# Layer-1 attention: two pairs of query tiles in one output bank, copied out together, and a new order of the value products and of the queries' cast

## The chip, the core and the metric

One core of a Trainium2 chip runs the whole program in one launch. The core has a matrix engine (TensorE, in the profile PE, and PEld for its weight loads), a vector engine (VectorE, DVE), a scalar engine (ScalarE, ACT), a general one (GpSimd, POOL) and a queue for transfers (SyncE, SP). Each works through its own list of instructions in order; semaphores tie the lists together. The metric is the device time of one execution in microseconds (us), lower is better.

## The reference, cut to what matters

The program is a transformer of two layers on 1024 tokens of width 256: a kernel attention and a mixture of experts, then the attention of layer 1 and a gated feed-forward. The change touches the attention of layer 1 alone:

```
q_latent = x @ wq_down ; kv_latent = x @ wkv_down          # ranks 192 and 64
q = concat(q_latent @ wq_nope, rope(q_latent @ wq_rope))   # 16 heads of 128 + 64
k = concat(kv_latent @ wk_nope, rope(kv_latent @ wk_rope))
v = kv_latent @ wv_up
scores = einsum('bthd,bshd->bhts', q, k) / sqrt(192)
probs  = softmax(where(causal, scores, min))
out    = einsum('bhts,bshd->bthd', probs, v) @ wo
```

Here b is 1 and t is 1024. The kernel folds the up-projections of keys and values into the queries and into the output weights, so a head works on latents of 64 numbers and 64 rotary ones.

## The kernel before, in words

All data stay in the core's memory. A head h of layer 1 (16 of them, h = 0 to 15, two in each pass of a loop) has a query tile and a key tile of 128 x 1024, each split into a rounded high part (`QH`, `KH`) and a rest (`QL`, `KL`); a product takes high x high, high x low and low x high. `p` is h mod 2 and picks the buffers; g = h - 1 is the head before, q = 1 - p.

The steps of a head have the following names in this document.

- **S0 to S7** (`a_scores`, L803 to L820): the scores of one tile of 128 queries with all its keys up to the diagonal. The tiles come in the `ORDER` 7, 1, 6, 0, 5, 3, 4, 2, so the number of keys is 1024, 256, 896, 128, 768, 512, 640, 384. Odd steps share one PSUM bank, even ones take turns in two pairs of banks. So S(i) waits until the exponential of S(i-2) (odd) or S(i-4) (even) has been read out.
- **max0 to max7** (`a_max`, DVE, L1015) and **exp0 to exp7** (`a_exp`, ACT, L947): the row maximum and the exponential, which writes the probabilities `PB` and their sums.
- **T0 to T9** (`a_transpose`, L836): 36 transposes of 128 x 128 in ten groups of 4 or 3 (groups 3, 4, 7 and 9 have 3), into two banks in turn. T(n) waits for lo(n-2).
- **hi0 to hi9** (`a_turned_hi`, ACT, L954) and **lo0 to lo9** (`a_turned_lo`, DVE, L1027): each group is copied out as a rounded high part and a rest.
- **V0 to V9** (`a_values`, L852 and L853): the products of a group with the values, two keys' tiles each. The groups belong to four pairs of query tiles, `PAIRS = (3, 0, 2, 1)`: V0 to V3, V4, V5 to V7, V8 and V9. Each pair accumulates into the left half (256 columns) of one PSUM bank, `O_BANK`. A pair's first V waits until the pair before it is copied out.
- **out0 to out3** (`a_out`, ACT): a pair is copied out by two copies of 64 x 256 (L962 to `QT`, L964 to `OC`, which lies in the buffer RT of the profile).
- **query cast** (`a_query_hi`, ACT, L918): `QH` of the next head, which POOL then needs for `QL` (L930). POOL also splits the keys (L925, L940) and adds and scales the output parts (`a_out_sum`, L1071 and L1075).

The order of each engine's list is written out by hand in `pe_head_1`, `act_head_1` and `dve_head_1`. The list of head h holds the end of head g as well: on PE it is S0, T5(g), S1, V2 V3(g), T6(g), S2, T7(g), S3, V4(g), T8(g), S4, T9(g), V5 V6 V7(g), T0, S5, T1, V8 V9(g), T2, S6, T3, S7, V0, V1, T4. Head 0 (`early`) leaves out what belongs to g; `pe_drain`, `act_drain` and `dve_drain` finish the last head.

Of the kernel before, what the change touches and what calls it, by code (L numbers as in the profile page):

```python
# [51 lines left out]
def build(nc, x, consts, wqkv, wo0, wr, up, down, wd, wqn, wkn, wqr, wkr, wv, wo1, rope, gu, gsus, dnw, ds, out,  # L52
          stop_after=99, dbg=None):
    ctx = ExitStack()
    with ctx:
# [68 lines left out]
        OC = RT[:].rearrange("p a b -> p (a b)")  # L124
# [16 lines left out]
        def sem(name):  # L141
            if name not in made:
                made[name] = ctx.enter_context(nc.semaphore(name))
            return made[name]
# [623 lines left out]
        S_SMALL, PT_BANKS, O_BANK = 4, (5, 6), 7  # L768
# [9 lines left out]
        def past(eng, name, value):  # L778

            if not (isinstance(value, int) and value <= 0):  # L780
                eng.wait_ge(sem(name), value)
# [21 lines left out]
        def a_scores(pe, h, p, i):  # L803
# [15 lines left out]
                last = nc.tensor.matmul(o, QL[:, p, tile(tt)], KH[:, p, n0:n1], start=False, stop=True)  # L819
            last.then_inc(sem("a_s"), 1)  # L820

        def group_parts(n):

            j, b = PAIRS[PAIR_OF[n]], BANK_OF[n]
            parts = [(k, t) for k in (2 * b, 2 * b + 1) for t in (2 * j, 2 * j + 1) if k <= t]
            return [(k, t, i * P) for i, (k, t) in enumerate(parts)]
# [4 lines left out]
        def a_transpose(pe, h, n):  # L831

            pe.wait_ge(sem("a_p"), 8 * h + READY[PAIR_OF[n]])
            past(pe, "a_pl", GROUPS * h + n - 1)
            for k, t, c in group_parts(n):
                last = nc.tensor.transpose(PS[:, PT_BANKS[n % 2], c:c + P], p_view(ORDER.index(t))[:, tile(k)], IDF[:, :])  # L836
            last.then_inc(sem("a_t"), 1)

        def a_values(pe, h, p, n):

            pair = PAIR_OF[n]
            j, b = PAIRS[pair], BANK_OF[n]
            pe.wait_ge(sem("a_pl"), GROUPS * h + n + 1)
            if b == 0:
                past(pe, "a_oc", 8 * h + 2 * pair)
            slot = n % 5
            for k in (2 * b, 2 * b + 1):
                final = k == 2 * j + 1
                c, skip = 256 * (k % 2), P if final else 0
                o = PS[:, O_BANK, skip:256]  # L850
                v = KVS[:, k, p * KVR:p * KVR + 2 * KVR]
                nc.tensor.matmul(o, v, PTH[:, slot, c:c + 256 - skip], start=(k == 0), stop=False)  # L852
                last = nc.tensor.matmul(o, v, PTL[:, slot, c:c + 256 - skip], start=False, stop=final)  # L853
            last.then_inc(sem("a_pv"), 1)

        def pe_head_1(pe, h, p, early=False):
            g, q = h - 1, 1 - p
            a_scores(pe, h, p, 0)
            if not early:
                a_transpose(pe, g, 5)  # L860
            a_scores(pe, h, p, 1)
            if not early:
                a_values(pe, g, q, 2)
                a_values(pe, g, q, 3)
                a_transpose(pe, g, 6)
            a_scores(pe, h, p, 2)
            if not early:
                a_transpose(pe, g, 7)
            a_scores(pe, h, p, 3)
            if not early:  # L870
                a_values(pe, g, q, 4)
                a_transpose(pe, g, 8)
            a_scores(pe, h, p, 4)
            if not early:
                a_transpose(pe, g, 9)
                a_values(pe, g, q, 5)
                a_values(pe, g, q, 6)
                a_values(pe, g, q, 7)
            a_transpose(pe, h, 0)
            a_scores(pe, h, p, 5)  # L880
            a_transpose(pe, h, 1)
            if not early:
                a_values(pe, g, q, 8)
                a_values(pe, g, q, 9)
            a_transpose(pe, h, 2)
            a_scores(pe, h, p, 6)
            a_transpose(pe, h, 3)
            a_scores(pe, h, p, 7)
            if early:
                pe.wait_ge(sem("kv_hi"), 2)  # L890
                pe.wait_ge(sem("kv_lo"), 1)
            a_values(pe, h, p, 0)
            a_values(pe, h, p, 1)
            a_transpose(pe, h, 4)
# [13 lines left out]
        def ring_rows(p):  # L908

            return slice(0, DR) if p == 0 else slice(DR, P)  # L910
# [42 lines left out]
            w = group_width(n)  # L953
            nc.scalar.copy(PTH[:, n % 5, 0:w], PS[:, PT_BANKS[n % 2], 0:w]).then_inc(sem("a_ph"), 1)  # L954

        def a_out(act, h, p, pair):

            act.wait_ge(sem("a_pv"), GROUPS * h + DONE[pair])
            past(act, "a_on", 2 * (h - 1) + 1 + pair // 2)
            j = PAIRS[pair]  # L960
            cols, o = slice(256 * j, 256 * j + 256), PS[:, O_BANK, 0:256]
            nc.scalar.copy(QT[ring_rows(p), bass.ds(h - p, 1), cols].rearrange("p o t -> p (o t)"), o[ring_rows(p)])\  # L962
                .then_inc(sem("a_oc"), 1)
            nc.scalar.copy(OC[ring_rows(p), cols], o[ring_rows(1 - p)]).then_inc(sem("a_oc"), 1)  # L964

        def act_head_1(act, h, p, early=False, final=False):
            g, q = h - 1, 1 - p
            if not early:
                a_turned_hi(act, g, q, 4)
                a_exp(act, g, q, 7)  # L970
                a_turned_hi(act, g, q, 5)
            a_exp(act, h, p, 0)
            if not early:
                a_turned_hi(act, g, q, 6)
                a_out(act, g, q, 0)
            a_exp(act, h, p, 1)
            if not early:
                a_turned_hi(act, g, q, 7)
            a_exp(act, h, p, 2)
            if not early:  # L980
                a_turned_hi(act, g, q, 8)
                a_out(act, g, q, 1)
            a_exp(act, h, p, 3)
            if not final:
                a_query_hi(act, h + 1, q)
            if not early:
                a_turned_hi(act, g, q, 9)
            a_exp(act, h, p, 4)
            a_turned_hi(act, h, p, 0)
            if not early:  # L990
                a_out(act, g, q, 2)
            a_turned_hi(act, h, p, 1)
            a_exp(act, h, p, 5)
            a_turned_hi(act, h, p, 2)
            if not early:
                a_out(act, g, q, 3)
            a_turned_hi(act, h, p, 3)
            a_exp(act, h, p, 6)

        def act_drain(act, h, p):  # L1000
            a_turned_hi(act, h, p, 4)
            a_exp(act, h, p, 7)
            a_turned_hi(act, h, p, 5)
            a_turned_hi(act, h, p, 6)
            a_out(act, h, p, 0)
            a_turned_hi(act, h, p, 7)
            a_turned_hi(act, h, p, 8)
            a_out(act, h, p, 1)
            a_turned_hi(act, h, p, 9)
            a_out(act, h, p, 2)  # L1010
            a_out(act, h, p, 3)

        def a_max(dve, h, p, i):
            dve.wait_ge(sem("a_s"), 8 * h + i + 1)
# [15 lines left out]
        def dve_head_1(dve, h, p, early=False):  # L1030
            g, q = h - 1, 1 - p
            if not early:
                a_turned_lo(dve, g, q, 4)
            a_max(dve, h, p, 0)
            if not early:
                a_turned_lo(dve, g, q, 5)
            a_max(dve, h, p, 1)
            if not early:
                a_turned_lo(dve, g, q, 6)
            a_max(dve, h, p, 2)  # L1040
            if not early:
                a_weights(dve, g, q)
                a_turned_lo(dve, g, q, 7)
            a_max(dve, h, p, 3)
            if not early:
                a_turned_lo(dve, g, q, 8)
            a_max(dve, h, p, 4)
            if not early:
                a_turned_lo(dve, g, q, 9)
            a_turned_lo(dve, h, p, 0)  # L1050
            a_max(dve, h, p, 5)
            a_turned_lo(dve, h, p, 1)
            a_turned_lo(dve, h, p, 2)
            a_max(dve, h, p, 6)
            a_turned_lo(dve, h, p, 3)
            a_max(dve, h, p, 7)

        def dve_drain(dve, h, p):
            for n in range(4, GROUPS):
# [2 lines left out]

        def a_out_sum(pool, h, p, part):

            pool_wait(pool, "a_oc", 8 * h + 4 + 4 * part)
            rows = ring_rows(p)
            js = slice(1, 3) if part else slice(0, 4, 3)
            o = QT[rows, bass.ds(h - p, 1), :].rearrange("p o (j b t) -> p (o j) b t", j=4, b=2)[:, js]
            c = OC[rows, :].rearrange("p (j b t) -> p j b t", j=4, b=2)[:, js]
            l = LB[rows, :].rearrange("p (t j b) -> p j b t", j=4, b=2)[:, js]  # L1070
            nc.gpsimd.tensor_tensor(c, o, c, ALU.add).then_inc(sem("a_os"), 1)  # L1071
            if part == 0:
                pool_wait(pool, "a_lb", 16 * h + 16)
            pool_wait(pool, "a_os", 2 * h + part + 1)
            nc.gpsimd.tensor_tensor(o, c, l, ALU.mult).then_inc(sem("a_on"), 1)  # L1075
# [851 lines left out]
```

## Time and profile before

| | |
|---|---|
| median of 3 runs | 866.91 us (866.45 to 867.88) |
| the profiled execution | 866.65 us, its span 864.9 us |
| granted TensorE clock, mean | 0.974 |
| PE busy | 752.6 us, 87% |
| PEld busy | 624.4 us, 72% |
| DVE busy | 620.4 us, 72% |
| ACT busy | 564.1 us, 65% |
| POOL busy | 437.1 us, 51% |
| heads of layer 1 | S0 of head 0 starts at 482.2 us, the last copy of the last head ends at 772.8 us |

The span is what the profile covers, from the first to the last instruction; the execution has 1.75 us outside it. Busy shares are averages over stages with different limits, so what this change is worth is read from the stage of the heads alone.

### The profile page before, as it was taken

To read this page: it belongs to the slowest core of one execution; us is meant where nothing else is said; L and a number is where in the kernel's file an instruction comes from. 1 tells how busy PE (TensorE), PEld (TensorE's weight loads), DVE (VectorE), ACT (ScalarE), POOL (GpSimd) and SP (SyncE) were. 2 spreads that over 40 slices of the span, in tenths; PEclk is the share of its full clock that TensorE was granted. 3 is DMA by queue.
4 is the path that set the end of the run, shared out by engine and by line. 5 is a ranking of instruction groups with operands and counts; after the bars stand their busy time and mean duration, and the time that the engine had idled before them with its cause. 6 is when DMAs were issued, how large, how long until landed. Compare 5 with 4: busy or idle time off the path is not lost.

```text
span 864.9 us, 16911 instructions
## 1 busy us (share of the span) xinstructions
PE 752.6 (87%) x5080; PEld 624.4 (72%) x5080; DVE 620.4 (72%) x1077; ACT 564.1 (65%) x1177; POOL 437.1 (51%) x469
## 2 busy tenths in 40 slices
PE   2917888889779999999889599999999999959898
PEld 1615666667557899988677488888887888849687
DVE  5496999999777978883699566666666666647663
ACT  4446888788526566644547688888888888853350
POOL 5164565656433334430489356577656766752320
PEclk9977999999999999999999899999999999999999
DMA  4006000000029200000000000000000000020001
GB/s 133 1 0 244 2 1 0 0 0 1 2 90 232 80 0 0 0 1 1 1 1 0 1 14 14 24 12 12 12 17 20 12 12 13 24 100 24 1 1 49
DMA packets 9001, 24.96 MB, mean 29 GB/s; under 512 B 3392, under 2 KB 6208, under 8 KB 8256
## 3 DMA queue, kind: packets, MB, share of 16 engines
q1 hardware_dynamic: 8960, 24.45, 9.0%
q8 instruction: 22, 0.36, 0.2%
q14 instruction: 19, 0.16, 0.1%
HBM read 23.33 MB, written 1.11 MB: 28 GB/s over the span
## 4 chain that ended last, share of the span: by engine, by line
PE 58%; DVE 16%; ACT 13%; issue 9%; POOL 2%; DMA 1%; ACTq 1%; DVEq 0%; SPq 0%; POOLq 0%
PE PS L151 8%; PE PS L152 7%; PE PS L153 7%; PE PS L836 4%; PE PS L852 3%; PE PS L819 3%; PE PS L298 3%; PE PS L853 3%; PE PS L814 3%; PE PS L815 3%; ACT PB L947 2%; DVE AL L375 2%; ACT PTH L954 2%; PE PS L302 2%; PE PS L561 2%
## 5 line engine op out<-in xcount | busy, mean ns | idle before, releaser
L1027 DVE TENSOR_TENSOR PTL<-PS,PTH 128x512 fp32r<-128x512 f32 (+1 forms) x160 | 101.3, 633 | 89.3 <-ACT PTH L954 88.6
L947 ACT ACTIVATE PB<-PS,NM 128x1024 f32<-128x1024 f32 (+7 forms) x128 | 95.3, 744 | 16.0 <-DVE NM L1015 14.2
L954 ACT CAST PTH<-PS 128x512 fp32r<-128x512 f32 (+1 forms) x160 | 86.7, 542 | 28.8 <-PE PS L836 28.0
L1015 DVE TENSOR_REDUCE NM<-PS 128x1 f32<-128x1024 f32 (+7 forms) x128 | 95.8, 749 | 11.4 <-PE PS L819 11.4
L350 ACT ACTIVATE AT<-PS 128x512 f32<-128x512 f32 (+1 forms) x160 | 86.2, 589 | 12.8 <-PE PS L264 12.7
L836 PE MATMUL PS<-IDF,PB 128*128 128x128 f32 x576 | 90.7, 276 | 2.2 <-DVE PTL L1027 2.2
L814 PE MATMUL PS<-KH,QH 128*128 128x512 f32 (+1 forms) x192 | 76.0, 396 | 14.3 <-ACT PB L947 7.4
L852 PE MATMUL PS<-PTH,KVS 128*128 128x256 f32 x320 | 79.6, 282 | 10.1 <-ACT RT L964 6.6
L819 PE MATMUL PS<-KH,QL 128*128 128x512 f32 (+1 forms) x192 | 76.1, 396 | 0.0
L349 ACT ACTIVATE AH<-PS 128x512 fp32r<-128x512 f32 (+1 forms) x112 | 65.1, 582 | 16.8 <-PE PS L264 16.7
L853 PE MATMUL PS<-PTL,KVS 128*128 128x256 f32 x320 | 75.6, 281 | 0.0
L375 DVE TENSOR_TENSOR AL<-AT,AH 128x512 fp32r<-128x512 f32 (+1 forms) x80 | 71.2, 891 | 4.9 <-POOL AH L366 3.6
L852 PEld LDWEIGHTS PS<-PTH,KVS 128*128 128x128 f32 x320 | 60.6, 189 | 16.4 <-ACT RT L964 7.2
L930 POOL TENSOR_TENSOR QL<-QT,QH 128x512 fp32r<-128x512 f32 x30 | 37.7, 1278 | 68.7 <-ACT QH L918 68.7
L360 POOL TENSOR_TENSOR AL<-AT,AH 128x512 fp32r<-128x512 f32 x32 | 43.1, 1346 | 55.2 <-ACT AT L350 55.2
L302 PE MATMUL PS<-AH,VRS 128*49 128x256 f32 x224 | 53.1, 276 | 18.9 <-DVE AL L375 11.5
L836 PEld LDWEIGHTS PS<-IDF,PB 128*128 128x128 f32 x576 | 65.0, 140 | 5.3 <-issue 2.8
L815 PE MATMUL PS<-KL,QH 128*128 128x512 f32 (+1 forms) x192 | 66.6, 347 | 0.0
L534 DVE SCALAR_TENSOR_TENSOR X<-PS,CMB,X 128x256 f32<-128x256 f32 x160 | 65.3, 474 | 0.0
L853 PEld LDWEIGHTS PS<-PTL,KVS 128*128 128x128 f32 x320 | 60.7, 190 | 0.0
L1075 POOL TENSOR_TENSOR QT<-RT,LB 64x512 f32 (+1 forms) x32 | 52.1, 1630 | 12.0 <-DMA LB<-l_rows 6.3
L814 PEld LDWEIGHTS PS<-KH,QH 128*128 128x128 f32 x192 | 36.6, 191 | 21.0 <-ACT PB L947 11.2
(287 smaller groups left out, 2247.5 us busy)
## 6 DMA issues: line engine op xcount, KB each, us to landing
LB<-l_rows SPq DMA_DIRECT2D x16, 256.0 KB, 3.5
WO<-in_wo SPq DMA_DIRECT2D x1, 3072.0 KB, 29.5
UP<-in_up SPq DMA_DIRECT2D x1, 2560.0 KB, 8.8
DOWN<-in_down SPq DMA_DIRECT2D x1, 2560.0 KB, 14.6
WQN<-in_wqn SPq DMA_DIRECT2D x1, 1536.0 KB, 6.7
WV<-in_wv SPq DMA_DIRECT2D x1, 1536.0 KB, 14.8
GU<-in_gu SPq DMA_DIRECT2D x1, 1536.0 KB, 7.2
X<-in_x SPq DMA_DIRECT2D x2, 512.0 KB, 3.9
```

The lines of the kernel that those rows point to most:

```text
L350: nc.scalar.activation(AT[g][:, cols], bank, ACT.Square).then_inc(sem("l0_sq"), 1)
L375: nc.vector.tensor_tensor(ATL[g][:, cols], AT[g][:, cols], f(AHI[g][:, cols]), ALU.subtract)\
L814: nc.tensor.matmul(o, QH[:, p, tile(tt)], KH[:, p, n0:n1], start=True, stop=False)
L815: nc.tensor.matmul(o, QH[:, p, tile(tt)], KL[:, p, n0:n1], start=False, stop=False)
L819: last = nc.tensor.matmul(o, QL[:, p, tile(tt)], KH[:, p, n0:n1], start=False, stop=True)
L836: last = nc.tensor.transpose(PS[:, PT_BANKS[n % 2], c:c + P], p_view(ORDER.index(t))[:, tile(k)], IDF[:, :])
L852: nc.tensor.matmul(o, v, PTH[:, slot, c:c + 256 - skip], start=(k == 0), stop=False)
L853: last = nc.tensor.matmul(o, v, PTL[:, slot, c:c + 256 - skip], start=False, stop=final)
L947: nc.scalar.activation(p_view(i), s_view(i), ACT.Exp, bias=stat(NM, p, i), accum_out=stat(LS, p, i))\
L954: nc.scalar.copy(PTH[:, n % 5, 0:w], PS[:, PT_BANKS[n % 2], 0:w]).then_inc(sem("a_ph"), 1)
L1015: nc.vector.tensor_reduce(stat(NM, p, i), s_view(i), axis=AX.X, op=ALU.max, negate=True).then_inc(sem("a_m"), 1)
L1027: nc.vector.tensor_tensor(PTL[:, slot, 0:w], PS[:, PT_BANKS[n % 2], 0:w], f(PTH[:, slot, 0:w]), ALU.subtract)\
```

## The change

The two pairs 3 and 0 now share the output bank, one in each half, and so do the pairs 2 and 1. An evacuation (out) takes both halves with two copies of 64 x 512, so there are out0 and out1 for a head in place of out0 to out3. Only V0 and V5 wait for an evacuation. In PE's list V4 moves ahead of T6 and S2, and T9 behind V7; behind T1 now come V8, V9, S6, T2, S7, T3, V0, V1, T4. On ACT the query cast moves from behind exp3 to the head of the list (behind exp7 of g), exp1 directly behind exp0, out0 behind hi6, out1 behind exp5, exp6 ahead of hi3. On DVE the reciprocal moves up behind max1, max5 goes ahead of lo0, and max6 and max7 one place up.

```diff
+        OUT_COLS = (slice(0, 4, 3), slice(1, 3))
+        OUT_SIDE = [int(PAIRS[i] > PAIRS[i ^ 1]) for i in range(4)]
...
             pe.wait_ge(sem("a_pl"), GROUPS * h + n + 1)
-            if b == 0:
-                past(pe, "a_oc", 8 * h + 2 * pair)
+            if b == 0 and pair % 2 == 0:
+                past(pe, "a_oc", 4 * h + pair)
...
-                o = PS[:, O_BANK, skip:256]
+                o = PS[:, O_BANK, 256 * OUT_SIDE[pair] + skip:256 * OUT_SIDE[pair] + 256]
...
                 a_values(pe, g, q, 2)
                 a_values(pe, g, q, 3)
+                a_values(pe, g, q, 4)
                 a_transpose(pe, g, 6)
...
             if not early:
-                a_values(pe, g, q, 4)
                 a_transpose(pe, g, 8)
             a_scores(pe, h, p, 4)
             if not early:
-                a_transpose(pe, g, 9)
                 a_values(pe, g, q, 5)
                 a_values(pe, g, q, 6)
                 a_values(pe, g, q, 7)
+                a_transpose(pe, g, 9)
...
+            a_scores(pe, h, p, 6)
             a_transpose(pe, h, 2)
-            a_scores(pe, h, p, 6)
-            a_transpose(pe, h, 3)
             a_scores(pe, h, p, 7)
...
+            a_transpose(pe, h, 3)
             a_values(pe, h, p, 0)
...
-            cols, o = slice(256 * j, 256 * j + 256), PS[:, O_BANK, 0:256]
-            nc.scalar.copy(QT[ring_rows(p), bass.ds(h - p, 1), cols].rearrange("p o t -> p (o t)"), o[ring_rows(p)])\
-                .then_inc(sem("a_oc"), 1)
-            nc.scalar.copy(OC[ring_rows(p), cols], o[ring_rows(1 - p)]).then_inc(sem("a_oc"), 1)
+            r, o = ring_rows(p), PS[:, O_BANK, :].rearrange("p (j t) -> p j t", j=2)
+            main = QT[r, bass.ds(h - p, 1), :].rearrange("p o (j t) -> p (o j) t", j=4)
+            nc.scalar.copy(main[:, OUT_COLS[part]], o[r]).then_inc(sem("a_oc"), 1)
+            corr = OC[r, :].rearrange("p (j t) -> p j t", j=4)
+            nc.scalar.copy(corr[:, OUT_COLS[part]], o[ring_rows(1 - p)]).then_inc(sem("a_oc"), 1)
...
                 a_turned_hi(act, g, q, 4)
                 a_exp(act, g, q, 7)
+            if not final:
+                a_query_hi(act, h + 1, q)
+            if not early:
                 a_turned_hi(act, g, q, 5)
             a_exp(act, h, p, 0)
+            a_exp(act, h, p, 1)
             if not early:
                 a_turned_hi(act, g, q, 6)
                 a_out(act, g, q, 0)
-            a_exp(act, h, p, 1)
-            if not early:
                 a_turned_hi(act, g, q, 7)
...
             a_exp(act, h, p, 5)
+            if not early:
+                a_out(act, g, q, 1)
             a_turned_hi(act, h, p, 2)
-            if not early:
-                a_out(act, g, q, 3)
+            a_exp(act, h, p, 6)
             a_turned_hi(act, h, p, 3)
-            a_exp(act, h, p, 6)
```

## Rows read from the trace of the kernel before

**Rows 1.** Waits from 500 to 760 us: total us, times, longest us

```profile
POOL QL L930 <- ACT QH L918: 64.2, 14, 7.6
...
PEld PS L814 <- ACT PB L947: 9.8, 15, 0.8
...
PEld PS L852 <- ACT RT L964: 7.2, 14, 0.8
```

**Rows 2.** Two heads as windows: us, busy us (instructions) of PE, PEld, DVE, ACT, POOL, clock, DMA

```profile
585.60:603.50 17.90, 16.77 (x123) 14.48 (x122) 11.66 (x20) 15.31 (x35) 11.88 (x10) 1.00 0.06 15
603.50:621.00 17.50, 16.69 (x124) 14.49 (x122) 11.59 (x19) 14.90 (x35) 11.82 (x10) 1.00 0.05 15
```

**Rows 3.** PE in one head: start us, us, line, operation [idle before <- releaser]

```profile
585.62 0.47 PE L814 MATMUL PS<-KH,QH 128*128 128x512 f32 x1
...
590.83 0.49 PE L836 MATMUL PS<-IDF,PB 128*128 128x128 f32 x3
591.86 0.33 PE L814 MATMUL PS<-KH,QH 128*128 128x128 f32 x1 [0.54 <-ACT PB L947]
...
594.41 0.49 PE L836 MATMUL PS<-IDF,PB 128*128 128x128 f32 x3
594.86 0.39 PE L852 MATMUL PS<-PTH,KVS 128*128 128x256 f32 x1
...
597.62 0.60 PE L836 MATMUL PS<-IDF,PB 128*128 128x128 f32 x4
598.81 0.39 PE L852 MATMUL PS<-PTH,KVS 128*128 128x256 f32 x1 [0.59 <-ACT RT L964]
...
599.79 0.63 PE L836 MATMUL PS<-IDF,PB 128*128 128x128 f32 x4
600.17 0.48 PE L814 MATMUL PS<-KH,QH 128*128 128x512 f32 x1
...
603.26 0.49 PE L836 MATMUL PS<-IDF,PB 128*128 128x128 f32 x3
603.51 0.47 PE L814 MATMUL PS<-KH,QH 128*128 128x512 f32 x1
```

**Rows 4.** ACT in the same head and the start of the next

```profile
590.46 0.37 ACT L962 COPY QT<-PS 64x256 f32 x1
...
591.24 0.47 ACT L947 ACTIVATE PB<-PS,NM 128x256 f32<-128x256 f32 x1
...
595.19 1.04 ACT L918 CAST QH<-QT 128x1024 fp32r x1
...
596.50 0.92 ACT L947 ACTIVATE PB<-PS,NM 128x768 f32<-128x768 f32 x1
...
603.79 0.48 ACT L954 CAST PTH<-PS 128x384 fp32r<-128x384 f32 x1 [0.30 <-PE PS L836]
...
605.74 0.59 ACT L954 CAST PTH<-PS 128x512 fp32r<-128x512 f32 x1 [0.90 <-PE PS L836]
```

**Rows 5.** ACT ahead of the heads: copies of 512 columns from PSUM

```profile
470.46 2.54 ACT L754 ACTIVATE QT<-PS 64x512 f32<-64x512 f32 x4 [0.73 <-PE PS L743]
...
479.88 1.07 ACT L760 COPY KT<-PS 128x512 f32<-128x512 f32 x2
```

**Rows 6.** DVE in the same head

```profile
594.06 0.69 DVE L1027 TENSOR_TENSOR PTL<-PS,PTH 128x512 fp32r<-128x512 f32 x1 [1.09 <-ACT PTH L954]
594.67 0.94 DVE L1015 TENSOR_REDUCE NM<-PS 128x1 f32<-128x768 f32 x1
...
596.64 0.56 DVE L1027 TENSOR_TENSOR PTL<-PS,PTH 128x384 fp32r<-128x384 f32 x1 [1.03 <-ACT PTH L954]
```

**Rows 7.** PE: T2 of head 0, S0 of head 1, T4 and T5 of head 15

```profile
493.65 0.63 PE L836 MATMUL PS<-IDF,PB 128*128 128x128 f32 x4 [1.67 <-DVE PTL L1027]
...
497.37 0.47 PE L814 MATMUL PS<-KH,QH 128*128 128x512 f32 x1
...
761.81 0.93 PE L836 MATMUL PS<-IDF,PB 128*128 128x128 f32 x7
```

More of the change, by code:

```diff
@@ L954, in a_turned_hi, with a_out @@
             nc.scalar.copy(PTH[:, n % 5, 0:w], PS[:, PT_BANKS[n % 2], 0:w]).then_inc(sem("a_ph"), 1)
[L956 to L960, printed above, removed]
-            cols, o = slice(256 * j, 256 * j + 256), PS[:, O_BANK, 0:256]
-            nc.scalar.copy(QT[ring_rows(p), bass.ds(h - p, 1), cols].rearrange("p o t -> p (o t)"), o[ring_rows(p)])\
-                .then_inc(sem("a_oc"), 1)
-            nc.scalar.copy(OC[ring_rows(p), cols], o[ring_rows(1 - p)]).then_inc(sem("a_oc"), 1)
+        def a_out(act, h, p, part):
+            act.wait_ge(sem("a_pv"), GROUPS * h + DONE[2 * part + 1])
+            past(act, "a_on", 2 * (h - 1) + 1 + part)
+            r, o = ring_rows(p), PS[:, O_BANK, :].rearrange("p (j t) -> p j t", j=2)
[3 more added lines that the diff above has]
+            nc.scalar.copy(corr[:, OUT_COLS[part]], o[ring_rows(1 - p)]).then_inc(sem("a_oc"), 1)
         def act_head_1(act, h, p, early=False, final=False):
@@ L981, in act_head_1 @@
                 a_turned_hi(act, g, q, 8)
-                a_out(act, g, q, 1)
             a_exp(act, h, p, 3)
-            if not final:
-                a_query_hi(act, h + 1, q)
             if not early:
@@ L989, in act_head_1 @@
             a_turned_hi(act, h, p, 0)
-            if not early:
-                a_out(act, g, q, 2)
             a_turned_hi(act, h, p, 1)
             a_exp(act, h, p, 5)
+            if not early:
+                a_out(act, g, q, 1)
             a_turned_hi(act, h, p, 2)
-            if not early:
-                a_out(act, g, q, 3)
+            a_exp(act, h, p, 6)
             a_turned_hi(act, h, p, 3)
-            a_exp(act, h, p, 6)
         def act_drain(act, h, p):
@@ L1004, in act_drain @@
             a_turned_hi(act, h, p, 6)
-            a_out(act, h, p, 0)
             a_turned_hi(act, h, p, 7)
             a_turned_hi(act, h, p, 8)
+            a_out(act, h, p, 0)
+            a_turned_hi(act, h, p, 9)
             a_out(act, h, p, 1)
-            a_turned_hi(act, h, p, 9)
-            a_out(act, h, p, 2)
-            a_out(act, h, p, 3)
         def a_max(dve, h, p, i):
@@ L1038, in dve_head_1 @@
             if not early:
+                a_weights(dve, g, q)
                 a_turned_lo(dve, g, q, 6)
@@ L1041, in dve_head_1 @@
             if not early:
-                a_weights(dve, g, q)
                 a_turned_lo(dve, g, q, 7)
@@ L1049, in dve_head_1 @@
                 a_turned_lo(dve, g, q, 9)
+            a_max(dve, h, p, 5)
             a_turned_lo(dve, h, p, 0)
-            a_max(dve, h, p, 5)
             a_turned_lo(dve, h, p, 1)
+            a_max(dve, h, p, 6)
             a_turned_lo(dve, h, p, 2)
-            a_max(dve, h, p, 6)
+            a_max(dve, h, p, 7)
             a_turned_lo(dve, h, p, 3)
-            a_max(dve, h, p, 7)
         def dve_drain(dve, h, p):
@@ L1063, in a_out_sum @@
         def a_out_sum(pool, h, p, part):
-            pool_wait(pool, "a_oc", 8 * h + 4 + 4 * part)
+            pool_wait(pool, "a_oc", 4 * h + 2 + 2 * part)
             rows = ring_rows(p)
-            js = slice(1, 3) if part else slice(0, 4, 3)
+            js = OUT_COLS[part]
             o = QT[rows, bass.ds(h - p, 1), :].rearrange("p o (j b t) -> p (o j) b t", j=4, b=2)[:, js]
```

## The prediction, as it was put on record before the changed kernel was timed

> **What bounds the kernel now.** I read the page first for the stage (the heads of layer 1 are a third of the span), then one window per head, then the waits, then the instructions of one head in order of time on PE, ACT and DVE. The windows say that PE is the fullest engine, 16.8 of 17.9 us, with ACT second at 15.3; POOL and DVE have a third of the time free, and the clock is at its full level, 1.00 [rows 2]. So PE's own list sets the pace and what it waits for is the whole prize. The list of waits names two kinds on PE: S3 for an exponential (L947) and a V for an evacuation (L964) [rows 1].
>
> Three places of the even head hold them [rows 3]. A group of 4 transposes takes 0.38 us until the next start (599.79 to 600.17), one of 3 takes 0.25 to 0.27 (603.26 to 603.51). So
> - T7 is through at 591.10, S3 starts at 591.86: 0.76 us. It waits for exp1, which has its maximum long since but stands on ACT behind hi6 and the two copies of out0 and starts only at 591.24 [rows 4].
> - T9 is through at 594.68, V5 starts at 594.86: 0.18 us, for out1.
> - T1 is through at 598.00, V8 starts at 598.81: 0.81 us, for out2, which stands behind exp4 and hi0; V5 to V7 fill the only bank.
>
> The sum is 1.75 us of the head's 17.89 (585.62 to 603.51). The odd head after it is 17.49 long. Over all, S0 of head 1 starts at 497.37 and T4 of head 15 ends 0.25 after 761.81, so 15 heads take 264.7 us, 17.65 each [rows 7].
>
> **What the change does to PE's own work.** No matmul is added or removed. 17.89 less 1.75 is 16.14. Three transitions change: V5 now follows S4 and not transposes. The first matmul behind transposes costs some 0.1 more (the V at 594.86 and at 598.81 take 0.39 each [rows 3], the line's mean is 0.28), V4 behind V3 loses about 0.04, S6 behind V9 wins 0.08 and V0 behind T3 loses as much. The floor of a head is 16.14 - 0.14 = 16.0 us.
>
> **ACT's list.** Before, 8 copies of 64x256 at 0.37, or 0.78 for two with their gap (590.46 to exp1 at 591.24) [rows 4], 3.1 a head. After, 4 copies of 64x512. The trace has no such copy at this line; the nearest are 64x512 from PSUM into the same `QT` (four in 2.54, 0.64 each) and 128x512 into stepped columns (two in 1.07, 0.54 each) [rows 5]. I take 0.60, so 2.4 a head; 0.7 us saved. The bounds are 0.37 (as now) and 0.74 (twice as now). Summing the slots of one head on ACT gives 14.3 us, below PE's 16.0: ACT does not become the bound by its sum, only by its order. So I walk one head, S0 at 0. The length of each piece is the distance between the starts in that same head, 23 pieces on PE, of which [rows 3] show the ones around the waits, less the waits and the three corrections above; on ACT and DVE in the same way [rows 4, 6].
>
> PE: T5 1.59, S1 1.95, V2 to V4 2.51, T6 3.82, S2 4.20, T7 5.63, S3 5.90, T8 6.36, S4 6.74, V5 to V7 7.99, T9 9.36, T0 9.63, S5 10.01, T1 10.92, V8 V9 11.30, S6 12.28, T2 13.34, S7 13.72, T3 14.45, V0 V1 14.72, T4 15.75, next S0 16.00.
>
> ACT: hi4 begins 0.53 behind T4's first transpose (603.26 to 603.79), at 0.28; exp7 0.65 to 1.22. Then **the query cast**, 0.94 until the next start, to 2.16. hi5 could begin at 2.25 at the earliest: before the change ACT stood idle there for 0.90 us (the cast at 605.74) [rows 4]. So the moved cast costs nothing, with 0.09 to spare; and taken out from behind exp3 it gives 0.94 back to hi9, exp4, hi0 and the rest. exp0 3.08 (its maximum is ready then), exp1 4.19, done 4.75: **S3 at 5.90 waits no more**, 1.1 to spare. hi6 4.66, out0 5.24 to 6.44 (V4 was done at 3.98), hi7 6.44, exp2 7.02 (max2), hi8 8.02, exp3 8.57, hi9 9.89 (T9 at 9.36), exp4 10.26, hi0 11.14, hi1 11.74, exp5 12.29, out1 12.97 to 14.17, hi2 14.17, exp6 14.72, hi3 15.51 to 15.93. V5 at 7.99 needs out0 at 6.44, 1.5 to spare. **V8 needs no evacuation**; V0 at 14.72 needs out1 at 14.23, 0.5 to spare: behind V9 now stand S6, T2, S7 and T3, 2.4 us of other work that hide it. exp4 begins 10.26 against 10.88 before (585.62 to 596.50), which carries the whole later half.
>
> DVE, with 0.69 for a lo of 512 columns, 0.56 for 384, 0.94 for max4 [rows 6]: lo6 is done 5.9 (T8 6.36), lo7 7.5 (V5 7.99), lo8 9.4 (T0 9.63, 0.2 to spare), lo2 15.5 (T4 15.75, 0.2). One place fails: **T1 waits for lo9**, now that T9 stands behind V7. T9's first transpose to hi9 0.53, hi9 to lo9 0.51, lo9 0.56 and 0.05 more is 1.65, and PE has only T9, T0 and S5 in between, 1.56. T1 stalls 0.09. Together 16.1 us a head.
>
> POOL: its `QL` waits 64.2 us over 14 heads for the query cast, 4.6 each [rows 1]; with the cast at 1.22 it follows the keys' low part at once and is done by about 8.2, half a head before use. The transfers of the row sums come at the same place, with the reciprocal moved by one maximum. Both are covered by the 6 us that POOL has free in a head of 17.9 [rows 2]. Were that cover gone, S0 would wait for `QL`.
>
> **The ends.** Head 0: T2 stood 1.67 us for lo0 [rows 7]; now S6 (1.06) runs in that time and max5 ahead of lo0 frees exp5. T2 stays at 493.6, and behind it only S7, T3, V0, V1, T4 are left: S0 of head 1 at 496.35, 1.0 earlier. The drain: hi9 stands behind out0 (1.2) in place of out1 (0.78) but hi7 no longer behind out0; the last reciprocal, which heads the path to the last scaling, moves 0.2 forward. V8 and V9 wait for nothing and end 1.4 us earlier, which nobody on the path needs, and the feed-forward's weights start their transfer 0.9 us earlier beside the last row-sum transfer, at a cost between 0 and 1 us; I take 0, as the two already overlap now without making it longer than in other heads.
>
> **The sum.** 15 heads x (17.65 - 16.1) = 23.2; head 0 1.0; drain 0.2: 24.4 us. The profiled execution took 866.65 (span 864.9), so 842.3. The median of the runs, 866.91, is 0.26 above it, so **842.5**.
>
> **Rivals.**
>
> *Thin margins.* Four places have 0.3 us or less (T1 -0.09, hi5 0.09, T0 and T4 0.2), and they lie on one loop of ACT and DVE. In even heads ACT is already 0.4 busier than in odd ones, 15.3 against 14.9, with the same work [rows 2]. If everything on ACT comes 0.25 late, T1 stalls 0.34 and the others stay hidden: 16.4, 847. If 0.6 late, T1 and T0 stall together, V0 too: 16.75, 852.
>
> *The merged copy saves nothing* (0.74 instead of 0.60): out0 has room, out1 is 0.4 to 0.5 late and uses up V0's margin; 16.1 to 16.3, 842 to 845. The gain then comes from the order alone.
>
> *The other side: the bank's handover is bare.* Before, four small evacuations; after, two that each hold a bank which V5 or V0 needs at once. It decides where out1 ends: V0 stands at 14.72, out1 must end past 16.3 for a head to be longer than now. For the change to lose, both copies, 1.2 us at V5 and 1.2 at V0, must lie bare: 16.0 + 2.4 = 18.4 a head, 878. For it: the waits at V before were of just this kind [rows 1]. Against: the walk has 1.5 and 0.5 us of other PE work over them, and ACT's sum leaves 1.7 a head. That independent products should go round through banks so that an evacuation lies beside the next group's matmuls, and that small pieces let work be done sooner where an unsaturated ScalarE holds up another engine, is what the Trainium skill says (Perfetto Trace Analysis, Matmuls and Optimizing Scalar/DVE Operations); by that rule alone this rival would be the forecast, and the time 878.
>
> *The waits only change their name*: the change sets waits elsewhere that add up to what is removed, and the time stays, 865 to 868. For it, 15.3 busy of 17.9 on ACT; against, the walk.
>
> **Chances and range.** The forecast (16.0 to 16.3 a head, 839.5 to 845.5, the merged copy's rival in it) 0.6; thin margins (846 to 855) 0.28; more returned than that but still faster 0.04; no change 0.03; bare handover 0.05. Faster 0.92, same 0.03, slower 0.05, where 0.2% (1.7 us) is about what this measurement tells from no change. The range: nothing can go below PE's floor (15 x 1.65 + 1.0 + 0.2 is 25.9, 841; 839.5 if the transitions are worth 0.1 more a head); up it takes in the thin margins at 0.6 us: 839.5 to 852.
>
> **What the changed profile should show.** Starts of S0 16.1 us apart and windows with PE over 95% busy. No wait of L814 for L947 at S3. No wait of V8, and V0 and V5 not waiting for the copy in `OC`. A small wait of L836 for L1027, at T1. 64 output copies in place of 128, each 0.54 to 0.64. The query cast directly behind exp7 and hi5 still 2.25 behind S0. POOL's wait for `QH` gone. T2 of head 0 with a wait below 0.8. Wrong it would be by a copy over 0.8 us, by the matmuls themselves being slower when they stand closer, or by a wait at V0, T0 or T4 that comes in every head.

## The result: 847.5 us against 867.2, in the range, 5 us above the number

The changed kernel takes 847.51 us (844.78 to 848.30, 4 runs), the kernel before 867.17 (866.45 to 867.88, 4 runs). The ratio is 0.9768, with a 95% interval of 0.9744 to 0.9792. Forecast were 842.5 us and a range of 839.5 to 852. Built and timed once more on another occasion the same kernel gave 845.94 us (ratio 0.9761, 0.9732 to 0.9789).

The page of the changed kernel, its busy line (profiled execution 848.30 us, span 846.6 us):

```profile
PE 749.2 (88%) x5080; PEld 625.8 (74%) x5080; DVE 625.8 (74%) x1077; ACT 549.3 (65%) x1113; POOL 437.7 (52%) x469
```

Two heads as windows, to be held against [rows 2]; the columns are the same:

```profile
579.70:595.90 16.20, 16.20 (x120) 14.35 (x120) 11.59 (x20) 14.29 (x31) 11.45 (x10) 1.00 0.06 16
595.90:612.40 16.50, 16.50 (x124) 14.45 (x122) 12.19 (x20) 14.03 (x31) 12.35 (x10) 1.00 0.05 16
```

PE is busy in all of both windows. ACT's 14.3 and 14.0 are what the walk summed (14.3). The waits of PE and its weight loads, and of POOL for its `QL`, from 497 or 500 to 742 us, against [rows 1]:

```profile
PEld PS L839 <- issue: 4.1, 15, 0.3
...
PEld PS L814 <- issue: 1.3, 6, 0.2
...
POOL QL L933 <- POOL KL L943: 4.8, 14, 0.4
```

S3 waits for no exponential and no V for an evacuation any more. What is new has no releaser in the profile: 15 times ahead of a transpose (L839), once a head, and 6 times ahead of S0 (L814), where the loop jumps back. (A third kind without a releaser, L818 inside the scores, 12.7 us, stood there before too, 12.5.) The even head, S0 at 579.68, shows where, against [rows 3]:

```profile
579.68 0.49 PE L814 MATMUL PS<-KH,QH 128*128 128x512 f32 x1
...
585.39 0.49 PE L839 MATMUL PS<-IDF,PB 128*128 128x128 f32 x3
585.64 0.30 PE L814 MATMUL PS<-KH,QH 128*128 128x128 f32 x1
...
589.08 0.95 PE L839 MATMUL PS<-IDF,PB 128*128 128x128 f32 x7
589.78 0.48 PE L814 MATMUL PS<-KH,QH 128*128 128x512 f32 x1
...
590.85 0.63 PE L839 MATMUL PS<-IDF,PB 128*128 128x128 f32 x4
592.19 0.45 PE L814 MATMUL PS<-KH,QH 128*128 128x512 f32 x1
...
595.70 0.49 PE L839 MATMUL PS<-IDF,PB 128*128 128x128 f32 x3
595.94 0.47 PE L814 MATMUL PS<-KH,QH 128*128 128x512 f32 x1
```

T7 to S3 is 0.25 us, where 1.03 stood before. T1, V8, V9 and S6's start are 1.34 apart, without the 0.81 ahead of V8. T1 at 590.85 waits for lo9, as the DVE row shows:

```profile
590.14 0.56 DVE L1025 TENSOR_TENSOR PTL<-PS,PTH 128x384 fp32r<-128x384 f32 x1 [0.25 <-ACT PTH L957]
```

It ends at 590.70, and T1 starts 0.15 later. ACT in that head, against [rows 4]:

```profile
580.68 1.05 ACT L921 CAST QH<-QT 128x1024 fp32r x1
582.01 0.59 ACT L957 CAST PTH<-PS 128x512 fp32r<-128x512 f32 x1 [0.28 <-PE PS L839]
...
583.94 0.46 ACT L950 ACTIVATE PB<-PS,NM 128x256 f32<-128x256 f32 x1
...
585.00 0.58 ACT L965 COPY QT<-PS 64x512 f32 x1
585.61 0.58 ACT L967 COPY RT<-PS 64x512 f32<-64x512 f32 x1
...
589.63 0.48 ACT L957 CAST PTH<-PS 128x384 fp32r<-128x384 f32 x1 [0.96 <-PE PS L839]
590.00 0.91 ACT L950 ACTIVATE PB<-PS,NM 128x768 f32<-128x768 f32 x1
```

The query cast lies in the former gap and hi5 still has 0.28 us of idle time ahead of it; exp1 starts at 4.26 of the head (walk: 4.19), out0 at 5.32 (5.24), exp4 at 10.32 (10.26). A merged copy takes 0.58.

[Rows 1] leave out a third line of the kernel before, which the prediction did not name either:

```profile
PEld PS L852 <- DVE PTL L1027: 5.2, 8, 0.7
```

It is V8 in the odd heads. The profile names the release that came last, lo0, which V8 does not need; V8's own lo8 ended 3.9 us earlier and the second copy of out2 0.14 earlier. So by the program it is the same gate, the evacuation, and the prediction's account of V8 holds for the odd heads as well. After the change this line is gone too.

Where the 18.3 us between the two spans lie, from the starts of S0 and of the output projection:

| stretch | before | after | difference |
|---|---|---|---|
| up to S0 of head 0 | 482.2 | 484.1 | +1.9 |
| head 0 | 15.2 | 14.0 | -1.2 |
| heads 1 to 15, to the end of the last T4 | 264.7 (17.65 each) | 244.9 (16.33 each) | -19.8 |
| from there to the first product of the output projection | 16.4 | 17.5 | +1.1 |
| from there to the end | 86.4 | 86.1 | -0.3 |

The change has nothing to do with the first row: in the second build of the same kernel S0 began at 481.8, and in the other experiments between 480.7 and 483.9. The heads repeat to 0.05 us from one build to the next, so the experiments below are read by the length of a head first and by the time second.

### The profile page after: what moved, and what is told of

Read it like the earlier page. It is cut to its first block, busy times and chain, and to the rows that moved or that the text cites. A ratio compares the mean times of both kernels' runs of the same rounds, so it can differ in the third digit from the quotient of the medians.

```text
span 846.6 us, 16800 instructions
## 1 busy us (share of the span) xinstructions
PE 749.2 (88%) x5080; PEld 625.8 (74%) x5080; DVE 625.8 (74%) x1077; ACT 549.3 (65%) x1113; POOL 437.7 (52%) x469
## 4 chain that ended last, share of the span: by engine, by line
PE 70%; DVE 14%; ACT 7%; issue 5%; POOL 2%; DMA 1%; DVEq 0%; ACTq 0%; SPq 0%; POOLq 0%
PE PS L151 9%; PE PS L839 8%; PE PS L152 8%; PE PS L153 8%; PE PS L819 5%; PE PS L856 4%; PE PS L814 4%; PE PS L815 4%; PE PS L855 4%; PE PS L298 3%; DVE AL L375 2%; PE PS L302 2%; PE PS L303 2%; PE PS L561 2%; ACT AT L350 1%
## 5 line engine op out<-in xcount | busy, mean ns | idle before, releaser
L350 ACT ACTIVATE AT<-PS 128x512 f32<-128x512 f32 (+1 forms) x160 | 86.4, 591 | 12.8 <-PE PS L264 12.8
L839 PE MATMUL PS<-IDF,PB 128*128 128x128 f32 x576 | 88.3, 276 | 1.4 <-DVE PTL L1025 1.4
L814 PE MATMUL PS<-KH,QH 128*128 128x512 f32 (+1 forms) x192 | 75.3, 392 | 8.0 <-DVE KL L1662 6.8
L839 PEld LDWEIGHTS PS<-IDF,PB 128*128 128x128 f32 x576 | 64.8, 140 | 7.9 <-issue 6.2
L1069 POOL TENSOR_TENSOR RT<-QT,RT 64x512 f32<-64x512 f32 x32 | 41.4, 1294 | 50.7 <-ACT RT L967 45.1
L303 PE MATMUL PS<-AL,VRS 128*49 128x256 f32 x224 | 50.1, 271 | 0.0
```

Source lines behind the costliest of these rows:

```text
L350: nc.scalar.activation(AT[g][:, cols], bank, ACT.Square).then_inc(sem("l0_sq"), 1)
L814: nc.tensor.matmul(o, QH[:, p, tile(tt)], KH[:, p, n0:n1], start=True, stop=False)
```

## The experiments

**The same kernel again.** No edit.

> The changed kernel once more, nothing edited. It separates what belongs to the kernel from what one execution brings. In the profiled execution the heads began 1.9 us later than in the one of before although nothing ahead of them was changed, and in the drain the last small transfer of the row sums took 2.17 us in place of 1.43. Walk theory: both are of that execution; here S0 of head 0 begins near 482 to 483 us, the transfer takes 1.4, a head is again 16.3 us, and the time is 845 to 848. Rival: the drain's transfer is slow in this order of the lists; it takes 2.1 or more again.

Measured 845.94 us. S0 of head 0 at 481.8, heads 16.25 (even) and 16.44 (odd, whose last gap is the one ahead of the next even S0), the small transfer 1.4 us, the drain 17.0 from the last T4 to the projection. The walk's reading holds: 1.9 us at the start and 0.7 in the transfer were that one execution's. The rest of the drain's loss, about 0.6, is the kernel's.

**The query cast back behind exp3.**

```diff
-            if not final:
-                a_query_hi(act, h + 1, q)
...
             a_exp(act, h, p, 3)
+            if not final:
+                a_query_hi(act, h + 1, q)
```

> The query cast goes back behind exp3 (ahead of hi9), all else as in the changed kernel. Walk theory: in the new order ScalarE also stands idle there, 0.96 us ahead of hi9, because T9 comes only behind V7; the cast of 0.94 fits into it, so the cast's move gives nothing beside the rest: 16.3 to 16.5 us a head, 845.5 to 851. Rival (each moved piece brings its own gain): the cast's 0.94 us stand ahead of hi9, exp4, hi0, exp5 and out1, V0 or T1 waits for them, 17.0 to 17.3 a head, 857 to 862. Both: GpSimd's wait for the cast returns, 4 us a head, and costs nothing.

846.58 us, ratio 0.9758 (0.9733 to 0.9782); heads 16.26 and 16.47. In the new order the cast is free at either place: the move, by itself, gives 0.0 us a head. GpSimd's wait for the cast is back, 3.3 us a head, and costs nothing. Its ACT rows show the 0.96 gap ahead of hi9 filled:

```profile
588.32 1.05 ACT L921 CAST QH<-QT 128x1024 fp32r x1
589.40 0.48 ACT L957 CAST PTH<-PS 128x384 fp32r<-128x384 f32 x1
```

**exp1 back behind out0.**

```diff
             a_exp(act, h, p, 0)
-            a_exp(act, h, p, 1)
             if not early:
                 a_turned_hi(act, g, q, 6)
                 a_out(act, g, q, 0)
+            a_exp(act, h, p, 1)
+            if not early:
                 a_turned_hi(act, g, q, 7)
```

> exp1 goes back behind hi6 and the first output copies, all else as in the changed kernel. Walk theory: exp1 would then start at 6.4 us of the head and be read out at 7.0, S3 stands at 5.96: a wait of 1.1 us at S3 in each head, of which nothing is covered; 17.3 to 17.4 a head, 861 to 864, most of the change's gain gone. Rival (the gain came from the shared bank and S3's wait was only lent): S3 waits, but the waits further on shrink by as much, 16.4 to 16.7 a head, 848 to 854.

861.49 us, ratio 0.9924 (0.9898 to 0.9951); heads 17.39. The waits from 500 to 740 us:

```profile
PEld PS L814 <- ACT PB L950: 14.1, 14, 1.1
```

One activation of 0.47 us in another place costs 1.05 us in each head. The walk had 17.3 to 17.4.

**ScalarE's order alone, in the kernel before.**

```diff
                 a_exp(act, g, q, 7)
+            if not final:
+                a_query_hi(act, h + 1, q)
+            if not early:
                 a_turned_hi(act, g, q, 5)
             a_exp(act, h, p, 0)
+            a_exp(act, h, p, 1)
             if not early:
                 a_turned_hi(act, g, q, 6)
                 a_out(act, g, q, 0)
-            a_exp(act, h, p, 1)
-            if not early:
                 a_turned_hi(act, g, q, 7)
...
             a_exp(act, h, p, 3)
-            if not final:
-                a_query_hi(act, h + 1, q)
```

> The kernel before with two moves on ScalarE alone: exp1 directly behind exp0, the query cast behind exp7 of the head before. Four small evacuations in one half of the bank, and the matrix engine's list as before. Walk theory: S3's 0.76 goes, exp4 comes 0.85 earlier because the cast is out of its way, so V8's wait for out2 shrinks from 0.8 to about 0.4; a head is 16.5 to 16.8 against 17.65, 850 to 855; so two thirds or more of the gain come from ScalarE's list and not from the bank. Rival (the bank is what binds): V5 and V8 wait more by what S3 waits less, 17.2 to 17.6 a head, 860 to 866.

866.63 us, ratio 0.9992 (0.9977 to 1.0006): nothing. Heads 17.55 and 17.76, on average the 17.65 of before. Here my expectation fell and the rival held in kind, a little beyond its upper end of 17.6 and 866: what S3 no longer waits comes back at V5 alone, while V8 waits less than before (0.27 for 0.59). The two rows of PE with a wait in an even head, S0 at 587.06:

```profile
596.50 0.39 PE L852 MATMUL PS<-PTH,KVS 128*128 128x256 f32 x1 [0.68 <-ACT RT L964]
600.12 0.39 PE L852 MATMUL PS<-PTH,KVS 128*128 128x256 f32 x1 [0.27 <-ACT RT L964]
```

S3 no longer waits, but V5 starts 9.44 us into the head, before it was 9.24. Its gate is the evacuation of V4's pair, which stands on ACT behind hi8 and exp2, and exp2 has moved back:

```profile
594.09 1.01 ACT L947 ACTIVATE PB<-PS,NM 128x896 f32<-128x896 f32 x1 [0.47 <-DVE NM L1015]
```

That is 7.03 of the head against 6.57: exp1 now precedes hi6, lo6 comes later, and max2 stands behind lo6 on DVE. PE arrived earlier at a gate that opens no earlier.

**The bank and PE's order alone**: the changed kernel with the cast behind exp3 and exp1 behind out0. The evacuations' and exp6's new places on ACT and the new order on DVE stay in it as well.

> The counterpart of the run that changed only ScalarE's order: here the shared bank, the merged copies, their new places and the new order of the matrix engine stay, while exp1 goes back behind out0 and the query cast behind exp3. Theory now (two gates in a row: exp1 for S3, the evacuations for V5 and V8; opening one only lengthens the wait at the next): S3 waits 1.1 us again and nothing else does, 17.3 to 17.5 a head, 860 to 863, so each half alone gives 0 to 0.3 of the 1.3 us that both give together. Rival (the bank is what binds, ScalarE's order adds little): 16.7 us or less a head, below 853.

860.69 us, ratio 0.9927 (0.9905 to 0.9950); heads 17.39. Its waits of PE for an exponential from 500 to 750 us:

```profile
PEld PS L814 <- ACT PB L950: 15.1, 15, 1.1
```

So the two moves on ScalarE alone give 0.0 us a head, the bank with the rest of the change 0.3, and both together 1.32. They are two gates in a row. The length is the same 17.39 as with exp1 alone moved back, so of the two moves it is exp1's that counts. What the shared bank gives apart from the new order on PE and DVE, no run shows.

**T9 back ahead of V5.**

```diff
             if not early:
+                a_transpose(pe, g, 9)
                 a_values(pe, g, q, 5)
                 a_values(pe, g, q, 6)
                 a_values(pe, g, q, 7)
-                a_transpose(pe, g, 9)
```

> T9 goes back ahead of V5, as in the kernel before, all else as changed. In the changed kernel T1 waits 0.16 us for lo9 in each head. Walk theory: lo7, on which T9 waits, is done 0.4 us before T9's new place, hi9 and lo9 come 1.3 earlier, T1 waits for nothing, V5 behind transposes costs 0.08 to 0.1: 16.25 to 16.35 a head, 0.5 to 1.5 us less in all, 844.5 to 847. Rival (T9's place behind V7 is needed, as T9 would wait for lo7 or hi9 would get in the way of exp3 and exp4): 16.6 to 16.9 a head, 850 to 855.

842.90 us, ratio 0.9713 (0.9696 to 0.9731); heads 16.06 and 16.28, 0.18 less, more than I expected. The waits of L839 are gone from the list; ACT now waits 18.8 us for maxima, which costs nothing. From the last product of S5 to T1 it is 0.32 in every head, where the changed kernel has 0.47: T1's wait there was 0.15, not 0.09. V5 behind transposes does cost 0.08 (0.20 to the next start for 0.12), but T9 and T0, now apart, take 0.63 in place of the 0.70 of seven transposes in a row (589.08 to 589.78 above), so the two cancel.

**PE's heads written out instead of a loop.**

```diff
-            with pe.Fori(1, H1 // 2) as i:
+            for i in range(1, H1 // 2):
```

> The matrix engine's loop over pairs of heads is written out, all else as changed. In the changed kernel every second head is 0.19 us longer (16.44 against 16.25), with an idle time that nothing releases ahead of S0 of the even heads, where the loop jumps back; the kernel before had no such gap there. Theory: the engine's waits no longer give its instruction queue time to run ahead, so the jump lies bare; written out, all heads take 16.25, 1.3 us less. Rival (the 0.19 come from ScalarE's or VectorE's loop, through a wait): the two lengths stay. Second rival: the longer list of instructions brings its own gaps of 0.1 us or more a head.

845.77 us, ratio 0.9743 (0.9726 to 0.9760); head 1 takes 16.24 and each of the 13 behind it 16.22. The odd heads' extra 0.2 was the jump back, and it is gone. The time cannot tell 1.6 us from the changed kernel's 845.9 to 847.5; the heads can.

**Four small copies in place of two merged ones.**

```diff
-            nc.scalar.copy(main[:, OUT_COLS[part]], o[r]).then_inc(sem("a_oc"), 1)
+            js = (0, 3) if part == 0 else (1, 2)
+            nc.scalar.copy(main[:, js[0]], o[r, 0])
+            nc.scalar.copy(main[:, js[1]], o[r, 1]).then_inc(sem("a_oc"), 1)
```

and the same for `corr`.

> Each evacuation of two pairs is made by four copies of 64x256 (0.37 each) in place of two of 64x512 (0.58), at the same place in the list and with the same waits, all else as changed. It prices the merging of the copies apart from the sharing of the bank. Walk theory: ScalarE's list grows by 0.36 us at out0 and at out1; out0 has over 1 us to spare, out1 ends 0.6 ahead of V0 and lo2 0.3 ahead of T4, so a head grows by 0 to 0.15, 16.35 to 16.5, 846 to 849. Rival (ScalarE's list is what now sets the pace): 0.7 us a head more, 17.05, 856 to 858.

846.38 us, ratio 0.9758 (0.9740 to 0.9775); heads 16.27 and 16.48, 0.03 more. Merging the copies as such is worth next to nothing here. An evacuation of it:

```profile
583.39 0.37 ACT L966 COPY QT<-PS 64x256 f32 x1
583.67 0.37 ACT L967 COPY QT<-PS 64x256 f32 x1
584.06 0.36 ACT L969 COPY RT<-PS 64x256 f32<-64x256 f32 x1
584.33 0.36 ACT L970 COPY RT<-PS 64x256 f32<-64x256 f32 x1
```

Two copies out of the same rows follow each other in 0.28 us, so four take 1.30 and not 1.56, against 1.19 for two merged ones.

**The early reciprocal in the drain.**

```diff
-            for n in range(4, GROUPS):
+            a_turned_lo(dve, h, p, 4)
+            a_weights(dve, h, p)
+            for n in range(5, GROUPS):
                 a_turned_lo(dve, h, p, n)
-            a_weights(dve, h, p)
```

> In the drain of the last head alone, the reciprocal of the row sums goes from behind lo9 to behind lo4, where its exponentials are all done; the two small transfers that bring it to all rows then start some 6 us earlier. All else as changed. Theory: from T4 of the last head to the output projection the path is the reciprocal, the two transfers (1.4 and 3.4 us) and the scaling, 5 us of it with every engine idle; now the scaling waits for out0 and the sum instead and starts 4.5 to 5.5 us earlier: 840 to 842. Rival: something else on the way (the weights' transfer, the second part of the sums) takes its place, below 1.5 us gained, 844.5 to 846.

843.19 us, ratio 0.9724 (0.9706 to 0.9741). From the last T4 to the projection it is 14.4 us, 2.6 below the 17.0 of the repeated kernel: about half of what I expected, between theory and rival. The path now goes through out1, as the ACT rows show:

```profile
750.84 0.58 ACT L965 COPY QT<-PS 64x512 f32<-64x512 f32 x1 [3.59 <-PE PS L856]
751.44 0.58 ACT L967 COPY RT<-PS 64x512 f32<-64x512 f32 x1
752.04 1.99 ACT L1125 CAST OTH<-QT 128x1024 fp32r<-128x1024 f32 x2
```

The cast of the output stands behind out1 in the list, and out1 waits for V9. V9 comes late for two reasons. V5 waits for out0:

```profile
746.89 0.36 PE L855 MATMUL PS<-PTH,KVS 128*128 128x256 f32 x1 [1.59 <-ACT RT L967]
```

And behind it PE computes most of its last products at half clock. The windows of that stretch (the clock is the column ahead of the DMA share):

```profile
746.00:748.00 2.00, 1.11 (x8) 1.14 (x9) 0.82 (x2) 1.20 (x3) 1.08 (x1) 0.90 0.01 2
748.00:750.00 2.00, 2.00 (x11) 2.00 (x11) 0.00 (x0) 0.00 (x0) 1.75 (x2) 0.50 0.00 0
```

**And out0 ahead of hi8 in the drain.**

```diff
             a_turned_hi(act, h, p, 7)
-            a_turned_hi(act, h, p, 8)
             a_out(act, h, p, 0)
+            a_turned_hi(act, h, p, 8)
             a_turned_hi(act, h, p, 9)
```

> The changed kernel with the early reciprocal in the drain and, there too, out0 between hi7 and hi8 instead of behind hi8. With the early reciprocal alone the path ran through out0 (it ended 6.4 us behind T4), V5 waiting 1.6 us for it, and the matrix engine then doing the last 20 products at half its clock, 0.50, 0.21 us each. Theory: V4 is done when hi7 ends, out0 ends 1.2 us earlier, V5's wait is below 0.7 and the clock stays at 1.00, the products take 0.12 each; the output projection begins 2.5 to 3.5 us earlier than with the early reciprocal alone, 839.5 to 841.5. Rival (the clock falls all the same, as the wait is only shortened): 841.5 to 843.

840.33 us, ratio 0.9687 (0.9656 to 0.9717); V5 starts right behind T9, the drain is 11.5 us. The same stretch:

```profile
746.00:748.00 2.00, 1.55 (x12) 1.27 (x12) 0.74 (x3) 1.93 (x5) 0.48 (x1) 1.00 0.48 129
748.00:750.00 2.00, 2.00 (x18) 1.88 (x16) 1.14 (x2) 0.33 (x1) 1.52 (x2) 1.00 0.01 2
```

18 products in 2 us, where there were 11. V5 now starts 5.3 us behind the start of T4 and not 6.8; these 1.5 us are the edit's. The last 20 products take 1.25 us less, and that is the clock, which the edit may or may not have saved. The kernel with PE's heads written out has the old drain and the same wait, and its clock stayed full (V5's row and a window of the same stretch):

```profile
747.26 0.36 PE L855 MATMUL PS<-PTH,KVS 128*128 128x256 f32 x1 [1.59 <-ACT RT L967]
...
748.00:750.00 2.00, 1.80 (x16) 1.66 (x14) 0.32 (x2) 0.16 (x1) 0.59 (x1) 1.00 0.05 6
```

Of the nine profiled executions with this wait of 1.6 to 1.7 us the clock fell in five (the changed kernel, its repeat, the cast back, the four copies, the early reciprocal) and stayed at 1.00 in four (T9 ahead of V5, the heads written out, exp1 back, the bank alone). With the wait gone it stayed at 1.00 in both kernels that have this edit. Two executions do not show that it must; the expectation was met in its number, and half of that may be luck.

**All of it**: T9 ahead of V5, PE's heads written out, both edits of the drain.

> All that the runs pointed to: T9 ahead of V5, the matrix engine's heads written out, the early reciprocal and out0 behind hi7 in the drain. Theory: 16.05 us in each head, 15 heads 4 us below the changed kernel, and the drain's 5 to 6: 835.5 to 838. Rival (the parts share what they give, or the written-out list costs in the drain): 839 to 842.

835.23 us (834.80 to 835.80), ratio 0.9625 (0.9607 to 0.9643), a little below the 835.5 that I had as the lower end. Three heads of it as windows:

```profile
576.10:592.20 16.10, 16.10 (x124) 14.46 (x122) 11.72 (x20) 14.29 (x31) 11.81 (x10) 1.00 0.07 18
592.20:608.20 16.00, 16.00 (x123) 14.36 (x121) 11.65 (x20) 14.04 (x31) 12.04 (x10) 1.00 0.06 18
608.20:624.20 16.00, 16.00 (x122) 14.38 (x121) 11.63 (x20) 14.28 (x31) 11.72 (x10) 1.00 0.07 18
```

Each head takes 16.04 us. That is 3.7% below the kernel before and 1.3 to 1.4% below the changed one.

## Why the prediction was right, and where it was off

**Right within 0.07: PE's floor.** The walk said 16.0 us for a head with nothing to wait for. The changed kernel with its heads written out takes 16.22, of which 0.15 is T1's wait: 16.07. (The 16.04 of the last kernel belong to another order, T9 ahead of V5.) Two of the small corrections do not show in the rows: V4 behind V3 takes 0.47 to the next transposes, as the 0.46 of before, and what V5 wins by following S4 is lost again by seven transposes in a row.

**Right: which waits go.** In the heads S3, V5 and V8 wait for nothing. The run with exp1 moved back returns S3's wait at the size that the walk gives, 1.05 us. The evacuations are hidden as forecast. The bare handover, the rival on the other side, did not come: V0 and V5 do not wait in any head. (Its 878 us leave out the 1.2 us won at the ends; with them it would have been 877.) The Trainium skill's rule (Perfetto Trace Analysis, Matmuls), that independent products should go round through banks so that an evacuation lies beside the next products, named that rival. Here two pairs share a bank, and the products that hide an evacuation are those of scores and transposes. Where the order gives no such cover, the handover is bare: in the drain V5 waits 1.6 us for out0.

**Mis-sized: "T1 stalls 0.09".** It was 0.15, so 0.9 us over 15 heads. The chain from T9 to T1 took 1.77 and not 1.65, because the first cast started after 0.55 and the last release took 0.15 instead of 0.05. Of a margin of nearly zero, each link's tenth counts in full.

**Not foreseen: the loop's jump.** Six times 0.22 us, ahead of S0 of the even heads; with some hundredths in the even heads the loop costs 1.6 in all. The kernel before shows no such gap: its heads were 17.49 and 17.89 for other reasons. But the gap is not bound to an engine that never waits. It stands in the same six places with exp1 moved back and in the run of the bank alone, where S3 waits about 1 us in every head; there all heads take 17.39, because S3's wait takes the 0.2 up. Why it is absent with the old list of PE, no run shows.

**Wrong: "the drain 0.2".** It lost 0.6 (1.1 in the profiled execution). I had walked the head to its end but not into the drain. T3 now stands behind S7, so T5 waits 0.25 for lo3 when S0 is not there to cover it, and hi9 stands behind the longer out0: the last reciprocal starts 7.69 us behind the start of T4 and not 7.44, 0.25 later where 0.2 earlier was forecast. The other 0.3 are in the transfer that brings the sums to all rows, 3.6 us for 3.3 (3.4 in the first build); why, stays open. V9 did not end 1.4 us earlier either, but 0.5 later in the repeated kernel, because V5 waits for out0 and the clock fell behind it. That costs nothing as long as the reciprocal is the path: written out, at full clock, the drain takes 17.1.

**Right in size, void in effect: the copies.** ScalarE's copies of a head went from 3.1 to 2.4 us, the 0.7 forecast. But four small copies in one go would have needed 2.6, so only 0.2 of it is the merging, and without it a head is 0.03 longer. The query cast "gives 0.94 back" was no gain either: in the new order there is 0.96 of idle time at its old place too. Both steps were true of ACT's list and void for PE. That the cast's move cost nothing was right.

The sum: 842.5, with 0.9 for T1, 0.9 for the floor, 1.6 for the loop and 0.8 for the drain, less 0.2 for head 0 (1.2 for 1.0), is 846.5, between the two medians of 845.9 and 847.5.

## What to carry to other kernels

When an in-order engine waits at several places of one period, walk all lists of a whole period before pricing one of the waits. Two gates in a row give little each (0.0 and 0.3 us a head) and 1.3 together, and a wait removed alone turns up at the next gate (0.76 us gone at S3, a head shorter by 0.0).

A move that only makes room in an engine's list is worth nothing where the engine stands idle at both places, as the query cast shows. Look at both gaps in the trace, and at the prologue and the drain, where the cover is missing; the drain's reciprocal and out0 were worth as much as a quarter of the whole change, for two moved lines.

## What was not expected of the hardware

- The same wait can be followed by either clock. In the drain V5 waits 1.6 us in nine of the profiled executions. In five the granted clock then fell to 0.50, the lower of its two levels (1.2 GHz), and a product with 256 columns took 0.21 us; in four it stayed at 1.00 and 0.12. The old order, with waits of 0.5 to 1.04 us in that stretch, did both as well: 1.00 in the kernel before, 0.50 with ScalarE's order alone. So one execution does not tell what an edit does to the clock.
- The jump of the matrix engine's loop shows as 0.22 us ahead of S0 in each of the nine kernels with the new order of its list and the loop, and in neither of the two with the old order. Where S3 waits it lengthens no head.
- Two ScalarE copies of 64x256 from the same rows to the same tile start 0.28 us apart, with a duration of 0.37; where source rows and target both change, 0.39. No run separates the two changes.
